# Moving the start of the next group into the group in hand, in the second layer of a two-layer decoder

## The diff under test

The next group's output product (now called `attended`), its norm 1, turns and queries are issued inside the group in hand, between the second norm and the down products; only group 0 has them in front. For that the layer input gets a tile `x1` apart from `x`, and the product is copied from PSUM to a new tile `y1` by ACT. The two chains no longer go in lockstep: each engine's order is written out by hand, with the second chain some steps behind on DVE (`lagging`). The loop over the groups is unrolled in Python. The bias product of the cross-attention's output comes first, before the wait, and for both tiles at once; the down product of the first half no longer waits for the second half's turns.

```diff
-def in_turns(*chains):
-
-
-    chains = list(chains)
-    while chains:
-        chains = [c for c in chains if next(c, chains) is not chains]
+def lagging(first, ahead, second):
+
+
+    for _ in range(ahead):
+        next(first, None)
+    both = [second, first]
+    while both:
+        both = [c for c in both if next(c, both) is not both]
+
+
+def alone(steps):
+
+    for _ in steps:
+        pass
...
+    def output_pe(self, pe, g):
+        w = self.w
+        pe.matmul(self.ch.banks[3][:, :], w.ones[0:1, 0:P], bcast(w.bvo[:, 1, :], 1, CTILES), start=True, stop=False)
         pe.wait_ge(self.a_ready, g + 1)
         for j in range(CTILES):
             for f in range(KT):
-                pe.matmul(self.ch.y(j), self.aT[:, f, j * P:(j + 1) * P], w.w[:, 3, f, :], start=(f == 0), stop=False)
-            mm = pe.matmul(self.ch.y(j), w.ones[0:1, 0:P], w.bvo[:, 1, :], start=False, stop=True)
+                mm = pe.matmul(self.ch.y(j), self.aT[:, f, j * P:(j + 1) * P], w.w[:, 3, f, :], start=False, stop=(j == CTILES - 1 and f == KT - 1))
         mm.then_inc(self.y_ready, 1)
-
...
+    def hidden_dve(self, dve, g):
+        link = ChainLinks(dve, self.h_links, Fp4Weights.QLINKS * CTILES, g)
...
+    def turn_hidden_pe(self, pe, g, j, part, bank):
+        if part == 0:
+            pe.wait_ge(self.hq_ready, g * CTILES + (j + 1))
+        if bank == 3 and j + part > 0:
+
+            pe.wait_ge(self.hT_ready, g * self.PARTS + 2 * j + part)
...
+    def down_pe(self, pe, g, j):
+        if j == 0:
+
+            pe.wait_ge(self.gate_ready, g * CTILES + CTILES)
+        pe.wait_ge(self.hT_ready, g * self.PARTS + 2 * j + 2)
+        for r in range(self.FT):
+            size = min(P, FI - r * P)
+            mm = pe.matmul(self.ch.y(j, 0), self.hqT[0:size, j, r, :], self.w.wdT[0:size, r, :], start=(r == 0), stop=(r == self.FT - 1))
+        if j == CTILES - 1:
+            mm.then_inc(self.y_ready, 1)
...
-                self.xin, self.x, self.xT = ch.sb("xin", [P, CTILES, D]), ch.sb("x", [P, CTILES, D]), ch.sb("xT", [P, KT, GT])
-                self.aT = ch.sb("aT", [P, CT, GT])
-                self.in_loaded, self.a_loaded, self.y_ready, self.stored = (
-                    ch.sem("in_loaded"), ch.sem("a_loaded"), ch.sem("y_ready"), ch.sem("stored"))
-                self.norm1 = Norm(ch, "norm1", self.xin, self.x, self.y_ready, half, self.stored, bank=0)
-                self.flip1 = Flip(ch, "flip1", self.x, self.norm1.ready, self.xT, ident)
+                self.x1, self.x, self.xT = ch.sb("x1", [P, CTILES, D]), ch.sb("x", [P, CTILES, D]), ch.sb("xT", [P, KT, GT])
+                self.aT, self.y1 = ch.sb("aT", [P, CT, GT]), ch.sb("y1", [P, CTILES, D])
+                self.in_loaded, self.a_loaded, self.y1_made, self.y1_ready, self.stored = (
+                    ch.sem("in_loaded"), ch.sem("a_loaded"), ch.sem("y1_made"), ch.sem("y1_ready"), ch.sem("stored"))
+                self.norm1 = Norm(ch, "norm1", self.x1, self.x1, lambda j: self.y1[:, j, :], self.y1_ready, half)
+                self.flip1 = Flip(ch, "flip1", self.x1, self.norm1.ready, self.xT, ident)
                 self.xa = CrossAttention(ch, context)
-                self.norm2 = Norm(ch, "norm2", self.x, self.x, self.xa.y_ready, half)
+                self.norm2 = Norm(ch, "norm2", self.x1, self.x, lambda j: ch.y(j), self.xa.y_ready, half, self.stored)
                 self.ff = Fp4FFN(ch, fp4)
-                self.norm3 = Norm(ch, "norm3", self.x, self.x, self.ff.y_ready, half)
-
-            def pe(self, pe, g):
+                self.norm3 = Norm(ch, "norm3", self.x, self.x, lambda j: ch.y(j, 0), self.ff.y_ready, half)
...
+            def attended_pe(self, pe, g, j):
+
+                if j == 0:
+                    pe.wait_ge(self.a_loaded, 16 * g + 16)
+                for c in range(CT):
+                    mm = pe.matmul(self.ch.y(j, 1), self.aT[:, c, j * P:(j + 1) * P], wo[:, c, :], start=(c == 0), stop=(c == CT - 1))
+                if j == CTILES - 1:
+                    mm.then_inc(self.y1_made, 1)
+
+            def attended_act(self, act, g):
+                act.wait_ge(self.y1_made, g + 1)
+                act.activation(self.y1[:, :, :].rearrange("p j c -> p (j c)"), self.ch.banks[1][:, :], ACT.Copy).then_inc(self.y1_ready, 1)
+
+            def queries_pe(self, pe, g):
+                self.xa.queries_pe(pe, g, self.xT, self.flip1.ready)
+
...
         def _(pe):
             fp4.setup_pe(pe)
             pe.wait_ge(w_loaded, 16)
-            with pe.Fori(0, NG, 1) as g:
-                in_turns(*(c.pe(pe, g) for c in chains))
+            for c in chains:
+                for j in range(CTILES):
+                    c.attended_pe(pe, 0, j)
+            one.flip1.pe(pe, 0)
+            one.queries_pe(pe, 0)
+            two.flip1.pe(pe, 0)
+            for g in range(NG):
+                more = g + 1 < NG
+                one.xa.rough_pe(pe, g, 0, one.norm3.var_ready)
+                two.queries_pe(pe, g)
+                one.xa.rough_pe(pe, g, 1)
+                two.xa.rough_pe(pe, g, 0, two.norm3.var_ready)
+                one.xa.turn_tops_pe(pe, g)
+                two.xa.rough_pe(pe, g, 1)
+                one.xa.scores_pe(pe, g, 0)
+                two.xa.turn_tops_pe(pe, g)
+                two.xa.scores_pe(pe, g, 0)
+                one.xa.scores_pe(pe, g, 1)
+                two.xa.scores_pe(pe, g, 1)
+                one.xa.values_pe(pe, g)
+                two.xa.values_pe(pe, g)
+                one.xa.output_pe(pe, g)
+                two.xa.output_pe(pe, g)
+                if more:
+                    one.attended_pe(pe, g + 1, 0)
+                    one.attended_pe(pe, g + 1, 1)
+                one.ff.turn_x_pe(pe, g)
+                if more:
+                    two.attended_pe(pe, g + 1, 0)
+
+                    pe.wait_ge(one.y1_ready, g + 2)
+                one.ff.gate_up_pe(pe, g, 0)
+                if more:
+                    two.attended_pe(pe, g + 1, 1)
+                two.ff.turn_x_pe(pe, g)
+                if more:
+
+                    pe.wait_ge(two.y1_ready, g + 2)
+                two.ff.gate_up_pe(pe, g, 0)
+                one.ff.gate_up_pe(pe, g, 1)
+                two.ff.gate_up_pe(pe, g, 1)
+                for part in range(2):
+                    for c in chains:
+                        c.ff.turn_hidden_pe(pe, g, 0, part, 3)
+                one.ff.down_pe(pe, g, 0)
+                two.ff.down_pe(pe, g, 0)
+                one.ff.turn_hidden_pe(pe, g, 1, 0, 3)
+                one.ff.turn_hidden_pe(pe, g, 1, 1, 2)
+                one.ff.down_pe(pe, g, 1)
+                if more:
+                    one.flip1.pe(pe, g + 1)
+                two.ff.turn_hidden_pe(pe, g, 1, 0, 3)
+                two.ff.turn_hidden_pe(pe, g, 1, 1, 2)
+                if more:
+                    one.queries_pe(pe, g + 1)
+                two.ff.down_pe(pe, g, 1)
+                if more:
+                    two.flip1.pe(pe, g + 1)
 
         @block.scalar
         def _(act):
             fp4.setup_act(act)
-            with act.Fori(0, NG, 1) as g:
-                in_turns(*(c.act(act, g) for c in chains))
+            for c in chains:
+                c.attended_act(act, 0)
+            one.flip1.act(act, 0)
+            one.xa.queries_act(act, 0)
+            two.flip1.act(act, 0)
+            for g in range(NG):
+                more = g + 1 < NG
+                two.xa.queries_act(act, g)
+                for c in chains:
+                    c.xa.turn_tops_act(act, g)
+                    c.xa.scores_act(act, g, 0)
+                for c in chains:
+                    c.xa.scores_act(act, g, 1)
+                for c in chains:
+                    if more:
+                        c.attended_act(act, g + 1)
+                    c.ff.turn_x_act(act, g)
+                    c.ff.gate_act(act, g, 0)
+                for c in chains:
+                    c.ff.gate_act(act, g, 1)
+                for part in range(2):
+                    for c in chains:
+                        c.ff.turn_hidden_act(act, g, 0, part, 3)
+                one.ff.turn_hidden_act(act, g, 1, 0, 3)
+                one.ff.turn_hidden_act(act, g, 1, 1, 2)
+                if more:
+                    one.flip1.act(act, g + 1)
+                two.ff.turn_hidden_act(act, g, 1, 0, 3)
+                two.ff.turn_hidden_act(act, g, 1, 1, 2)
+                if more:
+                    one.xa.queries_act(act, g + 1)
+                    two.flip1.act(act, g + 1)
 
         @block.gpsimd
         def _(pool):
-            with pool.Fori(0, NG, 1) as g:
-                in_turns(*(c.pool(pool, g) for c in chains))
+            for c in chains:
+                c.norm1.pool(pool, 0)
+            for g in range(NG):
+                for c in chains:
+                    c.norm2.pool(pool, g)
+                if g + 1 < NG:
+                    for c in chains:
+                        c.norm1.pool(pool, g + 1)
```

(174 more changed lines are left out.)

181 lines of the change are left out of this document (51 added, 130 removed).

## What the kernel has to compute

```python
B, T, D = 2, 1024, 256                     # x: (B, T, D); 16 heads; context of 77 rows
# _L1_attn_ref ends with
return attn.reshape(b, s, h * d) @ W_out   # 1024 -> 256
# _L1_xattn_ref, 16 heads of 16
alpha = softmax(q @ k.T / 4 + (1 - mask) * -1e9)
return (alpha @ v) @ wo + bo
# _L1_ffn_ref, hidden width 704; fp4_linear rounds x and w in blocks of 16
h = silu(fp4_linear(x, w_gate)) * fp4_linear(x, w_up)
return fp4_linear(h, w_down)
# the second layer
x = _layernorm(x + _L1_attn_ref(x, ...))
x = _layernorm(x + _L1_xattn_ref(x, ctx_1024, ctx_1024, ...))
x = _layernorm(x + _L1_ffn_ref(x, ...))
```

## Baseline

| | before |
|---|---|
| median of 3 timed runs | 3077.1 us (3074.01 to 3078.7) |
| the profiled execution's own time / its span | 3077.02 us / 3075.3 us |
| busy, share of the span: PE / DVE / ACT / POOL | 69% / 70% / 57% / 21% |
| granted TensorE clock, mean of the span | 0.735 |
| second layer's groups, us from the start of the span | about 2522 to 3075 |

### Profiler output for the unedited kernel

The page is one execution under the profiler, slowest core; times in us unless marked ns, Lnnn a source line. Parts: engine busy times, 40 slices in busy tenths (PEclk is TensorE's granted clock), DMA queues, the critical chain, the costliest instruction groups (busy, mean ns, idle before and its releaser), DMA issues. The chain is left out here.

```text
span 3075.3 us, 41814 instructions
## 1 busy us (share of the span) xinstructions
PE 2126.4 (69%) x11068; PEld 1192.1 (39%) x11068; DVE 2164.0 (70%) x10065; ACT 1749.5 (57%) x5691; POOL 654.3 (21%) x343
## 2 busy tenths in 40 slices
PE   6233645555565655556567999999999977778685
PEld 3122434334443433344442333333333343535353
DVE  5899999999999999999853555555555524543535
ACT  3688888888888888888613444444444432112111
POOL 0000000000000000000003666666666640000000
PEclk9555655565555555565558999999999987877687
DMA  5632222222222322222000000000000011101000
GB/s 121 133 91 61 57 55 58 57 59 56 55 60 46 69 46 64 51 64 51 19 1 7 12 16 16 7 15 15 14 12 15 11 59 35 41 0 41 0 7 7
DMA packets 86781, 123.30 MB, mean 40 GB/s; under 512 B 17444, under 2 KB 65224, under 8 KB 86600
## 3 DMA queue, kind: packets, MB, share of 16 engines
q1 hardware_dynamic: 86600, 121.37, 16.4%
HBM read 100.33 MB, written 21.00 MB: 39 GB/s over the span
## 5 line engine op out<-in xcount | busy, mean ns | idle before, releaser
L1493 ACT ACTIVATE mix_cand<-mix_pre,mixer_cbuf 128x32 f32<-128x32 f32 x2048 | 591.3, 289 | 166.6 <-DVE mix_pre L1423 83.7
L1490 ACT ACTIVATE mix_cand<-mix_state,mixer_cbuf 128x32 f32<-128x32 f32 x2048 | 653.1, 319 | 34.8 <-DVE mix_state L1415 4.6
L1410 DVE SCALAR_TENSOR_TENSOR mix_prod<-mixer_keys,mixer_cbuf,mix_cand 128x65 f32<-128x65 f32 x2048 | 579.0, 283 | 34.5 <-ACT mix_cand L1493 27.4
L1924 DVE TENSOR_REDUCE self_tops<-self_rough 128x2 f32<-128x1024 f32 x256 | 311.4, 1217 | 410.7 <-PE self_rough L1696 410.7
L1423 DVE SCALAR_TENSOR_TENSOR mix_pre<-mixer_keys,mix_gap,mix_state 128x32 f32<-128x32 f32 x2048 | 523.1, 255 | 27.7
L1415 DVE SCALAR_TENSOR_TENSOR mix_state<-mix_cand,mixer_cbuf 128x32 f32<-128x32 f32 x2048 | 503.5, 246 | 0.1
L1522 PE MATMUL mix_out<-all_ident,mix_state 128*128 128x128 f32 x512 | 162.2, 417 | 486.5 <-ACT mix_flat L1474 430.4
L1910 POOL TENSOR_TENSOR self_psum<-self_psum,self_prob 128x1024 f32<-128x1024 f32 x192 | 451.4, 2351 | 160.3 <-ACT self_prob L1837 150.9
L1837 ACT ACTIVATE self_prob<-self_sco 128x1024 f32<-128x1024 f32 x256 | 261.3, 1023 | 119.6 <-PE self_sco L1709 106.5
L1522 PEld LDWEIGHTS mix_out<-all_ident,mix_state 128*128 128x128 f32 x512 | 82.8, 207 | 568.8 <-ACT mix_flat L1474 501.4
L874 POOL TENSOR_TENSOR mix_st_norm_rstd<-mix_st_norm_var,mix_half 128x2 f32<-128x2 f32 x24 | 16.7, 697 | 1316.1 <-DVE mix_st_norm_var L867 1316.1
(11 more groups left out here) (386 smaller groups left out, 3314.9 us busy)
## 6 DMA issues: line engine op xcount, KB each, us to landing
mixer_keys<-k_rows SPq DMA_DIRECT2D x256, 260.0 KB, 4.9
aT_rows<-self_aT SPq DMA_DIRECT2D x32, 256.0 KB, 2.3
two_aT<-aT_rows SPq DMA_DIRECT2D x8, 1024.0 KB, 8.0
coef_rows<-mixer_coef SPq DMA_DIRECT2D x4, 1280.0 KB, 6.9
mixer_cbuf<-coef_rows SPq DMA_DIRECT2D x64, 80.0 KB, 5.5
k_rows<-mixer_krow SPq DMA_DIRECT2D x32, 65.0 KB, 4.8
proj_xin<-in_xT SPq DMA_DIRECT2D x8, 256.0 KB, 3.3
mix_st_xin<-in_x SPq DMA_DIRECT2D x8, 256.0 KB, 5.6
```

Source lines behind the costliest of these rows:

```text
L1410: dve.scalar_tensor_tensor(prod[:, b, :], keys[:, h, b, s_, :], coef(NIB, h, s_, b), cand[:, b, s % 2, :], ALU.mult, ALU.mult, accum_out=g ...
L1490: act.activation(cand[:, b, (s + 1) % 2, NS:2 * NS], state[:, hp, sp_, b, :], ACT.Copy, scale=cbuf[:, h, KEEP, b, s_:s_ + 1]).then_inc(kep ...
L1493: act.activation(cand[:, b, (s + 1) % 2, 0:NS], pre[b], ACT.Tanh, scale=cbuf[:, h, BETA, b, s_:s_ + 1]).then_inc(c_ready[b], 1)
L1924: dve.tensor_reduce(tops[:, kh, t, :], rough[:, :, :], AX.X, ALU.max).then_inc(rough_taken, 1)
```

## A guess before measuring

No engine full; PE stands still at a serial chain's hand-overs. 23 us idle plus 10 us clock, 33 us for each of four groups, 132 us, minus 16 us, leaves about 115 us off 3077: 2962 us, range 2935 to 3005 us.

## On the chip

Run time went down by 3.7%.

| | before | after |
|---|---|---|
| median of the timed runs | 3075.56 us (4 runs) | 2963.18 us (4 runs, 2959.56 to 2964.85) |
| ratio to before, 95% interval | | 0.9632 (0.9616 to 0.9649) |
| span of the profiled run | 3075.3 us | 2962.7 us |
| granted clock, mean of the span | 0.735 | 0.754 |
| second layer: first product of group 0 to the end | 553.9 us | 438.8 us |

The kernel is 112 us faster, and the second layer alone is 115.1 us shorter (3075.3 - 2521.4 before, 2962.7 - 2523.9 after); the rest of the kernel takes the same time within 3 us.

What follows compares the result with a forecast made beforehand.

Steps and rivals of the forecast that it cites:

- The idle time of PE: Second layer's groups: four PE waits at hand-overs, together 29.7 us, mostly filled with other work; 23 us removed per group.
- The hidden rows: PE's 9.26 us wait for rounding the hidden rows: turns and queries go into it, 4 us left.
- The clock: Sixteen output products, their bias products and some scores per group run near the fast pace: about 10 us per group.
- The ends: First group's output product and norm 1 stay in front, last group has nothing for its gaps: minus 16 us.
- The lockstep: Second layer's groups: a serial chain through PE, DVE and ACT, taken twice in lockstep, so PE stands still at each hand-over.
- The division: PE's 4.03 us wait for the values' division: the second chain's values cover the first one's division, 1 us left.
- The forecast of a slower end: In-order queues hold finished work behind unready work: plus 8 us for each of three groups, about 3101 us; chance 0.03.

Runs made afterwards that it cites:

- the first filler: The kernel before with 20 useless 128x256 products added on PE in the division's gap of 4.0 us: 3068.58 us, ratio 0.9977.

## Review

### Why the prediction was right in its sum, and which of its steps were wrong

The main cause: PE no longer stands still while DVE normalises and rounds. Most of that is the moved work. With the next group's output product, norm 1, turns and queries put back to the front of their own group, and all else as changed, the kernel took 3033.7 us; with them moved, 2963.2 us. So moving them is worth 70 of the 112 us. The other 41 us came with nothing moved. They are the sum of four other parts of the change: the lag between the chains, the first chain's division finished first, the bias product in front, and the first half's down product let go early. The lag is not what was gained by: with the work moved and the chains in lockstep as before, the three others kept, the kernel took 2942.2 us, 132 us less than before and 21 us less than the change itself.

- **The idle time of PE.** The forecast was that 29.7 us of four waits in a group would shrink to 7: 2 us for the second norm and rounding, 4 for the hidden rows, 0 for the first norm, 1 for the division. Measured were 2.4, 4.1, 0 and 0.7 us. All waits together fell from 34.0 to 12.5 us in a period, 21.5 us where 23 were forecast. With nothing moved the wait at the rounding was 9.3 us, so of the 9.9 us by which it shrank 3.0 are not the moved work's. The four sizes were right, and two of them had another reason than the one given: the hidden rows and the division, below.
- **The hidden rows.** This step failed. The forecast was that the next group's turns and queries would fill the wait for the rounding of the hidden rows. With them put back to the front of their own group that wait was 3.4 us in a period, no longer than the 4.1 us with them moved, against 11.8 us before. What stands in the gap is the down product of the group's first half, which used to wait for the second half's turns: in the kernel with the work moved and the chains in lockstep it covers 6.8 us, and of the longest wait of 9.26 us 2.6 are left. The forecast named no such filler, so the size came out by luck. This is read from the traces; the down product's order was not turned back alone.
- **The clock.** The forecast was 10 us a group from output products, their bias products and some scores at the higher rate. PE's work in a period fell from 101.7 to 90.4 us, 11.3 us, with the mean granted clock up from 0.76 to 0.92. Of that the output and bias products gave 7.0 us (13.2 to 6.2 us), the turns of the hidden rows 2.0 us, the queries 1.4 us and the gate and up products 1.3 us. The scores were named wrongly: their two large groups took 11.5 us before and 12.9 us after. The next group's output product lost too, 16.0 us for 14.1 us: behind the wait of 2.41 us the granted clock was 0.55 for 2.8 us. That idling is what slows the output products was shown by itself: in the kernel before, nine useless products in the gap in front of them turned their granted clock from 0.50 to 1.00, 12.7 us into 6.8 us, and the kernel took 3053.8 us, 25 us less, with more work.
- **The ends.** The forecast took 33 us for each of four groups, less 16 us because the first group's output product stays in front and the last group has nothing to fill its gaps with: 116 us. Measured were 101.0 us over three periods, 6.4 us in front of them and 7.8 us behind: 115.1 us. The last group still shows a wait of 9.32 us for the rounding.
- **The lockstep.** This step failed. The prediction counted the lockstep among the reasons for PE's standing still ("taken twice in lockstep"). With the work moved, every engine in lockstep was 21 us faster than with the lag (18.9 us by the length of the second layer): PE waited 8.3 us in a period against 12.5 us. The lag splits the 14 us of the next output product, so that only 7 us stand in front of the first chain's turns, which then wait 2.4 us, and there is a wait of 2.1 us at the turned maxima. What the lag does without any moved work was not run by itself.
- **The division.** The reason given, that the second chain's values cover the first one's division, was wrong: PE had those values to do before the change too. What closed this gap is mainly one order on DVE: finish the first chain's multiplication before the second chain's reciprocal of 3.4 us. With the work moved, the chains in lockstep and that order alone turned back, the kernel took 2968.3 us, and the second layer was 24.8 us longer than in the 2942.2 us kernel: the wait rose by 2.3 us a group, and the output products behind it fell to half the clock, another 4.5 us. Of the 4.03 us before, the bias product put in front covers 1.1 us, that order 2.3 us, and 0.7 us stay.
- **The forecast of a slower end** (queues that hold finished work behind work not yet ready) did not come true as a loss, but the lag's waits of 2.4 us and 2.1 us look like that effect in small.
- **The written-out loop** was worth nothing: alone it took 3075.8 us, ratio 1.0003 (0.9993 to 1.0012).

Not separated: the bias product put first and the first half's down product let go early are in all the kernels with moved work, and in the one with nothing moved; what each gives in time alone was not run. Where the lag waits longer was read from two traces, not isolated.

### What to carry to other kernels

When two independent chains wait on the same slower engine, first bring in work that depends on neither, and put it as one block in front of the wait. Staggering the chains is a separate decision, to be timed by itself, as here it gave back 21 us of 132. Look also for work of the group itself that waits for more than it needs: here half of the down products could stand in the gap. And when a kernel changes several things, turn each back alone before a closed gap is credited to one of them. When two chains share an engine for a step made of a long and a short operation, finish the first chain before beginning the second. Count a gap on the tensor engine twice: once for its length, and once for the half-rate work behind it, which here cost more (6.0 us at the division, before the change) than the gap itself (4.0 us).

### What the runs showed of the hardware

- A wait of 2.98 us was followed by output products at a granted clock of 0.50, while the same products after a wait of 0.72 us ran at 1.00. In the kernel before, 4.03 us of idling came first. A shorter wait can be enough: in the change the clock was 1.00 up to the wait of 2.41 us in front of the turns of the rounded rows, and behind it:

```profile
2704.24:2707.00 2.76, 2.76 (x9) 2.40 (x10) 2.59 (x6) 1.79 (x2) 0.00 (x0) 0.55 0.00 0
```

- Useless products in the gap of 4.0 us kept the clock at 1.00 and gained 6.7 us a group, although the products behind them started no earlier.
- An idle gap is not the only thing that precedes a fall. In the kernel before, the rough scores slow down with PE busy all the time. From the timeline of PE before:

```profile
2823.49 0.37 PE L686 MATMUL two_bank<-late_xa_bias,late_xa_onesb 3*128 3x462 bf16 x1
...
2826.22 0.56 PE L686 MATMUL two_bank<-late_xa_bias,late_xa_onesb 3*128 3x462 bf16 x1
```

The same instruction takes 0.37 us and then 0.56 us, with no idle time between them. The window over this stretch and the scores behind it has a mean granted clock of 0.76 before, 0.80 after and 0.76 in the kernel with moved work in lockstep. After the change a wait of 1.04 us stands at the place where the rough scores slow down, so there idling is not ruled out. The cause was not tested.

- A 128x256 float32 product shows as two instructions of 0.22 us each, so that 20 of them took 8.9 us. Counting rows of a profile as products made the first filler twice too long.
